# Last experts: second bias moved to the residual rows, shift placed later, rows in six slots

### What is the reference?

```python
x = _layer_norm(src + attn, ln1_g, ln1_b)
keys = (x @ router_w + router_b)[..., 0]
expert_idx = jnp.remainder(jnp.floor(keys).astype(jnp.int32), N_EXPERTS)
for e in range(N_EXPERTS):
    h = jax.nn.relu(x @ W1[e] + b1[e])
    y = h @ W2[e] + b2[e]
    ff_out = ff_out + jnp.where((expert_idx == e)[..., None], y, 0.0)
return _layer_norm(x + ff_out, ln2_g, ln2_b)
...
x = x + _L1_ffn_ref(...)
```

### What was edited?

GpSimd now adds the second bias to the residual part of the rows in the heads stage, one operation for each block, ahead of the scatter. The last stage's VectorE no longer forms `bx`; the final sum reads the residual from the loaded rows. The rows have six slots in place of four, since they are held until the final sum. The shift of a unit stands behind the next unit's bias add and the final sum of the unit before it. SyncE issues the weights of unit u first and then the rows of unit u+2, which wait for the final sum of unit u-4.

```diff
+NR = 6
-        rg = sb("rg", [P, NX, 2, RW])
+        rg = sb("rg", [P, NR, 2, RW])
-        bx = sb("bx", [P, 4, 2, D])
...
+            def residual(b):
+
+                p.wait_ge(s["xn"], b + 1)
+                nc.gpsimd.tensor_tensor(x4(b), x4(b), R("b2").unsqueeze(1).broadcast_to([P, T, D]), ALU.add
+                                        ).then_inc(F["res"], 1)
...
                 p.wait_ge(F["slot"], r + 1)
+                p.wait_ge(F["res"], round_tiles(r).stop // T)
...
                 if b > 0:
                     norm1(b - 1)
+                    residual(b - 1)
...
             dispatch(len(ROUNDS) - 2)
+            residual(B - 1)
             deviation1(B - 1)
...
+            for u in range(NX, NR):
+                rows(u, place(u))
             for u in range(NX, U1):
-                e, at = expert(u), place(u)
+                e = expert(u)
                 sp.wait_ge(s["pre"], u - NX + 1)
-                sp.wait_ge(s["ids"], u - NX + 1)
-                sp.wait_ge(s["xT_ps"], u - NX + 1)
-                rows(u, at)
                 sp.wait_ge(s["y_ps"], u - NX + 1)
                 weights(u, e)
+                r = u + NR - NX
+                if r < U1:
+                    at = place(r)
+                    sp.wait_ge(s["yo"], r - NR + 1)
+                    sp.wait_ge(s["ids"], r - NR + 1)
+                    rows(r, at)
...
-                nc.vector.tensor_tensor(bx[:, u % 4, :, :], rg[:, u % NX, :, D:2 * D],
-                                        R("b2").unsqueeze(1).broadcast_to([P, 2, D]), ALU.add)
...
-                nc.vector.tensor_tensor(yo[:, u % NX, :, :], yn[:, u % 2, :, :], bx[:, u % 4, :, :], ALU.add
+                nc.vector.tensor_tensor(yo[:, u % NX, :, :], yn[:, u % 2, :, :], rg[:, u % NR, :, D:2 * D], ALU.add
...
                     ahead(u + 1)
                 if u >= 2:
                     final(u - 2)
+                if 1 <= u <= U1:
+                    shift(u - 1)
                 if u < U1:
                     statistics(u)
-                    shift(u)
```

More of the change, by code:

```diff
@@ L1390, in rows @@
             def rows(u, at):
-                sp.dma_start(rg[:, u % NX, :, :], slots1[ds(at, PAIR), :].rearrange("(t p) w -> p t w", p=P)
-                             ).then_inc(s[f"g{u % NX}"], 16)
+                sp.dma_start(rg[:, u % NR, :, :], slots1[ds(at, PAIR), :].rearrange("(t p) w -> p t w", p=P)
+                             ).then_inc(s[f"g{u % NR}"], 16)
             sp.wait_ge(F["e_of"], 1)
@@ L1415, in turn @@
             def turn(u):
-                pe.wait_ge(s[f"g{u % NX}"], 16 * (u // NX + 1))
+                pe.wait_ge(s[f"g{u % NR}"], 16 * (u // NR + 1))
                 for t in range(2):
-                    ins = nc.tensor.transpose(bank[4 * (u % 2)][:, t * P:(t + 1) * P], rg[:, u % NX, t, 0:D], W("ident"))
+                    ins = nc.tensor.transpose(bank[4 * (u % 2)][:, t * P:(t + 1) * P], rg[:, u % NR, t, 0:D], W("ident"))
                 ins.then_inc(s["xT_ps"], 1)
@@ L1490, in ahead @@
             def ahead(u):
-                v.wait_ge(s[f"g{u % NX}"], 16 * (u // NX + 1))
+                v.wait_ge(s[f"g{u % NR}"], 16 * (u // NR + 1))
                 v.wait_ge(s[f"w{u % NX}"], 16 * (u // NX + 1))
-                nc.vector.tensor_tensor(bx[:, u % 4, :, :], rg[:, u % NX, :, D:2 * D],
-                                        R("b2").unsqueeze(1).broadcast_to([P, 2, D]), ALU.add)
-                nc.vector.tensor_tensor(pre[:, u % 2, :, :], rg[:, u % NX, :, 0:D],
+                nc.vector.tensor_tensor(pre[:, u % 2, :, :], rg[:, u % NR, :, 0:D],
                                         wx[:, u % NX, WP - D:WP].unsqueeze(1).broadcast_to([P, 2, D]), ALU.add
@@ L1536, in second_dve @@
                     final(u - 2)
+                if 1 <= u <= U1:
+                    shift(u - 1)
                 if u < U1:
                     statistics(u)
-                    shift(u)
         def second_pool(p, s):
             def numbers(u):
-                p.wait_ge(s[f"g{u % NX}"], 16 * (u // NX + 1))
+                p.wait_ge(s[f"g{u % NR}"], 16 * (u // NR + 1))
                 if u >= NI:
                     p.wait_ge(s[f"s{u % NX}"], 32 * ((u - NI) // NX + 1))
-                nc.gpsimd.tensor_copy(ids[:, u % NI, :], rg[:, u % NX, :, 2 * D]).then_inc(s["ids"], 1)
+                nc.gpsimd.tensor_copy(ids[:, u % NI, :], rg[:, u % NR, :, 2 * D]).then_inc(s["ids"], 1)
             def deviation(u):
@@ L1583, in _ @@
                 sp.dma_start(slots0[ds(half * (N // 2), N // 2), :].rearrange("(p r) d -> p (r d)", p=P),
-                             rg[:, :, :, :].rearrange("p s t w -> p (s t w)")[:, 0:N * D // (2 * P)]).then_inc(GL["fill"], 16)
+                             rg[:, 0:NX, :, :].rearrange("p s t w -> p (s t w)")[:, 0:N * D // (2 * P)]).then_inc(GL["fill"], 16)
             first_sp(sp, X0)
@@ L1603, in _ @@
             lines["vector"] = Line(v, sem("vector_done"))
-            nc.vector.memset(rg[:, :, :, 0:2 * D], 0.0).then_inc(ready, 1)
-            nc.vector.memset(rg[:, :, :, 2 * D:], float(PAD)).then_inc(ready, 1)
+            nc.vector.memset(rg[:, 0:NX, :, 0:2 * D], 0.0).then_inc(ready, 1)
+            nc.vector.memset(rg[:, 0:NX, :, 2 * D:], float(PAD)).then_inc(ready, 1)
             one_head_dve(v, A, W("bk0"), W("gauss"))
```

### What does the profiler show before the change?

How to read it: one execution, slowest core, us unless ns; L and a number is a source line. 1 busy time by engine, 2 the same in 40 slices (tenths; PEclk the granted TensorE clock), 3 DMA queues, 4 the chain that set the end, 5 groups by cost and what they waited for, 6 DMA issues and landing times.

```text
span 816.3 us, 15717 instructions
## 1 busy us (share of the span) xinstructions
PE 689.8 (84%) x5688; PEld 418.0 (51%) x5688; DVE 581.1 (71%) x1338; ACT 489.0 (60%) x1071; POOL 390.1 (48%) x419
## 2 busy tenths in 40 slices
PE   3999996399659999699999989998999898189980
PEld 2767665399627777333434343433334233179970
DVE  3568877133246774889999999999999992537772
ACT  1645542133116565179898979987898887047650
POOL 4365876500168846240343528360836035217774
PEclk9999997699869999779999999999999999589995
DMA  5899000178311002003040405140323022278730
GB/s 169 318 421 417 32 27 21 38 210 220 107 33 29 14 8 52 7 16 64 15 66 8 72 8 85 47 66 14 65 67 62 12 14 79 62 238 249 253 118 21
DMA packets 82157, 78.11 MB, mean 96 GB/s; under 512 B 54805, under 2 KB 72334, under 8 KB 79648
## 3 DMA queue, kind: packets, MB, share of 16 engines
q1 hardware_dynamic: 76992, 66.22, 29.6%
q0 software_dynamic: 4800, 9.82, 3.7%
q10 hardware_dynamic: 288, 1.06, 0.4%
HBM read 33.95 MB, written 31.68 MB: 80 GB/s over the span
## 4 chain that ended last, share of the span: by engine, by line
PE 42%; DVE 32%; issue 12%; POOL 7%; ACT 3%; DMA 3%; POOLq 0%; SPq 0%; ACTq 0%; DVEq 0%
DVE qrows L1125 25%; PE psum L366 6%; PE psum L389 5%; PE psum L991 5%; PE psum L811 4%; PE psum L823 4%; POOL out L1559 3%; PE psum L977 3%; PE psum L376 3%; ACT shared L1078 2%; PE psum L1014 2%; PE psum L353 1%; POOL slots L722 1%; PE psum L321 1%; PE psum L1019 1%
## 5 line engine op out<-in xcount | busy, mean ns | idle before, releaser
L1125 DVE TENSOR_REDUCE qrows<-psum 128x2 f16<-128x1024 f32 x256 | 295.6, 1223 | 8.8 <-PE psum L966 7.6
L1078 ACT ACTIVATE shared<-psum 128x512 f32<-128x512 f32 x512 | 268.5, 602 | 45.9 <-PE psum L977 42.7
L991 PE MATMUL psum<-shared,vh 128*32 128x256 f32 x2048 | 164.1, 400 | 0.0
L977 PE MATMUL psum<-qs,ks 32*128 32x512 f16 x512 | 145.4, 393 | 3.4 <-ACT shared L1078 3.3
L966 PE MATMUL psum<-ks,qs 32*128 32x512 f16 x512 | 102.5, 401 | 12.5 <-DVE qrows L1125 11.5
L977 PEld LDWEIGHTS psum<-qs,ks 32*128 32x128 f16 x512 | 42.0, 91 | 110.5 <-ACT shared L1078 72.5
L483 ACT ACTIVATE pr<-psum,nmax 128x512 f32<-128x512 f32 x64 | 44.1, 689 | 69.1 <-DVE nmax L587 67.7
L389 PEld LDWEIGHTS psum<-vv,pr 128*128 128x128 f32 x512 | 65.6, 192 | 21.2 <-issue 20.3
L1296 POOL TENSOR_TENSOR qT<-qT,r_all 128x512 f32<-128x512 f32 x7 | 8.9, 1271 | 137.1 <-ACT qT L1084 137.1
L991 PEld LDWEIGHTS psum<-shared,vh 128*32 128x32 f32 x2048 | 43.1, 110 | 55.2 <-issue 40.1
L389 PE MATMUL psum<-vv,pr 128*128 128x128 f32 x512 | 67.7, 276 | 0.0
(11 more groups left out here) (231 smaller groups left out, 1249.2 us busy)
## 6 DMA issues: line engine op xcount, KB each, us to landing
shared<-experts SPq DMA_DIRECT2D x35, 578.0 KB, 4.8
slots<-rg SPq DMA_DIRECT2D x17, 1040.0 KB, 26.5
rg<-slots SPq DMA_DIRECT2D x19, 260.0 KB, 3.3
x_rows<-x SPq DMA_DIRECT2D x8, 256.0 KB, 2.9
slots<-rg SPq DMA_DIRECT2D x2, 1024.0 KB, 6.3
rg<-slots SPq DMA_DIRECT2D x16, 128.0 KB, 2.5
expert_rows<-yo SPq DMA_DIRECT2D x16, 128.0 KB, 4.1
slots<-x_rows,slot_all POOLq DMA_INDIRECT x64, 2.2
```

The source lines that it names most:

```text
L977: nc.tensor.matmul(x, ks[rows, n // G % 2, n % G, c, :], qs2[rows, n % 2, :], start=True, stop=True).then_inc(s["t_full"], 1)
L991: ins = nc.tensor.matmul(MIX[32 * j:32 * j + 32, part], vh[:, n // G % 2, at:at + 32], ptm[:, m % 4, j, part], start=(n % 2 == 0 and c == ...
L1078: ins = nc.scalar.activation(ptm[:, m % 4, k % 4, :], x, ACT.Exp, scale=SCALE_H)
L1125: return nc.vector.tensor_reduce(qrows[:, n // G % 2, n % G, t, 32 * j + 24:32 * j + 57:32], pair, AX, ALU.max, negate=True)
```

### What were the times without the change?

| | |
|---|---|
| time, median of 3 runs | 816.41 us (813.75 to 817.22) |
| profiled execution: time, span | 818.2 us, 816.3 us |
| TensorE, VectorE, ScalarE, GpSimd busy | 84%, 71%, 60%, 48% of the span |
| first rows of the last stage reach TensorE | 716.16 us after the span's start |
| last statistics begin | 797.30 us |
| last scatter is issued | 806.73 us |

### What was expected?

The prediction took the last stage to be bound by SyncE's ordered loads, a weights cycle of 4.16 us for a unit against 4.00: thirteen units +2 us, about 1 us given back, so 817.5 us, range 813.0 to 821.5 us.

### Faster or slower?

New time over old: 1.0063, so slower.

The changed kernel takes 822.95 us (median of 18 runs, 819.11 to 826.42) against 817.16 us for the kernel before in the same measurement: a ratio of 1.0063, 95% interval 1.0045 to 1.0081. It is slower, outside the predicted range of 813.0 to 821.5 us.

A forecast was written before the change was run, and what follows sets the result against it.

The forecast's parts named there:

- The gain that was expected: Last stage: bias add and power wait leave VectorE's work, TensorE's 3.73 us then bounds a unit; 4 us off, about 812.3 us.
- VectorE's loop with GpSimd: Last stage: shift to shift 4.00 us, including 0.84 us waiting for GpSimd's power and 0.43 us bias add; 2.73 us without both.
- The ring through the weights: Last stage: final sum, row and weights loads, products, statistics, final sum three units on; 4.16 us for a unit against 4.00.
- The sum for the end: Last stage total: thirteen units give +2 us, about 1 us comes back; practically no change, 817.5 us.
- the ramp and the earlier shift: Last stage: these two were to give back about 1 us of the thirteen units' +2 us.
- A reading of the kernel before: Last stage, SyncE's loads before the change: weights were said to wait only for the second product; no size given.
- The strongest way to slower: Last stage: weights behind a 260 KB load land in 5.7 us, cycle 4.4 us, time 821 us; slower by over 0.5%: 0.26.
- the eight adds: Heads: GpSimd's eight residual adds were said to meet idle time there; no cost was counted.

### Why was the prediction wrong?

**Main cause.** SyncE issues its loads in program order. The change makes the rows of unit u+2 wait for the final sum of unit u-4 and puts the weights of unit u+1 behind that wait. So a weights load leaves too late, and TensorE stands still ahead of the hidden product (the first of the expert's two): 7.7 us of such waits in the last stage, none before, and a pace of 4.375 us for a unit in place of 4.00. With SyncE's old order and all the rest of the change the kernel took 810.28 us, 0.64% under the kernel before (0.39% to 0.89%); with the new order put alone into the kernel before it took 828.72 us, 1.8% over it. So the order loses all that the rest gains, and more.

With the old order the weights still stand behind a row load. What differs is one unit of age: the weights of a unit stand behind the final sum of six units back, not five, and left 7.14 us ahead of their product (762.02 to 769.16 us) in place of 5.25 us (763.25 to 768.50 us). The place of the row loads changed in the same run, and four rows were loaded at the start in place of six; no run changed the age alone.

**The gain that was expected held.** The prediction said that VectorE's loop with GpSimd sets 4.00 us for a unit, that taking the bias add (0.43 us) and the wait for the power (0.84 us) out of it would leave TensorE's 3.73 us as the bound, and that this is worth 4 us. With the old order the pace was 3.73 us and the gain 5.6 us (interval 3.2 to 7.3 us, from the ratio). How that gain divides between the bias add and the shift was not measured.

**The ring through the weights was named, but sized too small.** This is the step that failed. The prediction followed the right ring: final sum, row load, weights load, hidden product and the second product behind it, statistics, and the final sum three units on. It gave the ring 4.16 us for a unit, where 4.375 us were measured, and put the ring's first turn at nothing. Its terms, and what one turn measured:

| term | predicted, us | measured, us |
|---|---|---|
| hidden product to the start of the statistics | 3.73 | 4.01 |
| start of the statistics to the row load | 2.6 | 2.73 |
| row load to weights load | 1.14 | 1.18 |
| weights load to the hidden product three units on | 5.0 | 5.25 |
| sum, and a third of it | 12.47, 4.16 | 13.17, 4.39 |

The largest slip, 0.28 us, took a repetition interval for a latency. TensorE's 3.73 us is the distance from one hidden product to the next; the time from the start of one to the end of the product behind it and on to VectorE is 1.97 + 1.95 us and the steps between, 4.01 us. The weights' 5.0 us was the median time to landing; the product starts 0.25 us later than that. With some 13 units, 0.22 us more for each is 2.8 us.

**The sum for the end.** The prediction took 13 units at 0.16 us, 2 us in all, and let the ramp and the earlier shift give back 1 us. The starts of the statistics show what came:

| from statistics to statistics, us | before | after |
|---|---|---|
| unit 0 to unit 3 | 11.67 | 11.20 |
| unit 3 to unit 16 | 51.99 | 58.50 |
| unit 16 to unit 18 | 7.32 | 6.14 |

The thirteen units in the middle cost 6.5 us, not 2. Twelve of them took 4.375 us each on average, 4.5 us more than before in all. The first took 6.00 us, 2.0 us more. The weights of unit 5 are the first that stand behind a row load waiting for a final sum, that of unit 0; the hidden product of unit 5 waits 2.03 us for them, and the second product of unit 4 stands behind it (changed kernel, timeline):

```profile
735.07 0.42 DVE L1540 TENSOR_TENSOR yo<-yn,rg 128x256 f32<-128x256 f32 x1
...
735.69 0.38 SPq L1400 DMA_DIRECT2D rg<-slots  x1
...
737.25 0.36 SPq L1396 DMA_DIRECT2D shared<-experts  x1
...
742.39 1.97 PE L1440 MATMUL psum<-exT,shared 128*128 128x256 f32 x8 [2.03 <-DMA shared<-experts]
```

The first and the last row of the table gave back 1.65 us, more than the 1 us that was allowed. That leaves 4.9 us between the first and the last statistics, and 0.6 us came behind them. The medians differ by 5.8 us; the prediction had 1. It also counted from 816.41 us, the median of three runs; over 18 runs the kernel before has 817.16 us, so 0.75 us of the distance between 817.5 and 822.95 us come from there.

**A reading of the kernel before.** The prediction said that before, the weights waited only for the second product. They stood behind a row load there as well: late in the stage the rows left at 779.36 us and the weights 0.56 us behind them, and TensorE waited for no weights.

**The strongest way to slower** was named with the pace that came, 4.4 us, but through a weights load of 5.7 us. The median landing stayed at 5.0 us, so a slower load was not the cause. That the pace agrees is luck, and the 821 us set beside it lacked the 2.0 us of the first turn.

**The heads.** The prediction said that the eight adds meet idle time of GpSimd. Without them (and so without the second bias) the kernel took 822.14 us, a ratio of 1.0084 to the kernel before (1.0054 to 1.0114) against 1.0063 with them (1.0045 to 1.0081): no cost that can be measured.

The Trainium skill, in "DMA: Bandwidth & Descriptors", section "Rules for kernel authors", advises to issue a transfer early and wait for it late, so that its fixed cost is hidden. These runs agree: the 578 KB loads landed after 5.0 us at the median in both orders, and cost TensorE nothing when they left 7.14 us ahead of their product, 7.7 us in all when they left some 5.25 us ahead.

### What carries over to other kernels?

In a queue that issues in program order, a load inherits every wait that stands ahead of it: before lengthening the life of one buffer, ask what is queued behind the load that refills it. Write the ring that the new wait closes, divide it by the number of units that it spans, and compare that with the present pace; use latencies from start to end for its terms, not repetition intervals, and count the first turn by itself. When the ring comes out close to the pace, look for an order of the queue by which the load waits for an older event: here the rows of a unit ahead of its weights, waiting for a final sum one unit older, turned a loss of 0.63% into a gain of 0.64%.

### What did the runs show of the hardware?

Loading the register that gives the next load's address costs SyncE issue time: with the register loaded between them, two loads started 1.18 us apart (762.07 and 763.25 us after the change), and with both registers loaded ahead of the waits 0.56 us apart (779.36 and 779.92 us before).

TensorE's clock did not rise at the same point of the last stage in every profile. The stage starts after 12.2 us of waiting, at a granted clock of 0.50, which is 1.2 GHz. Stretches of the kernel before: busy us of each engine with its instructions in brackets, then granted clock, DMA share, GB/s.

```profile
722.00:724.00 2.00, 1.72 (x8) 1.54 (x9) 0.00 (x0) 0.72 (x3) 0.00 (x0) 1.00 0.97 343
```

The same stretch, and the one behind it, after the change:

```profile
722.00:724.00 2.00, 1.23 (x4) 0.73 (x3) 0.00 (x0) 1.10 (x3) 0.00 (x0) 0.50 0.96 327
724.00:727.00 3.00, 3.00 (x9) 2.26 (x8) 0.00 (x0) 0.84 (x2) 0.00 (x0) 0.50 0.87 312
```

The second unit's hidden product took 1.99 us before and 3.74 us after, 1.75 us of the 2.9 us by which the profiled executions differ ahead of the first statistics. Whether the change has a part in it is open: the product took 3.74 us in both profiled kernels that have the eight adds (the change, and the change with SyncE's old order), and 1.99 us in all three that do not. The other 1.13 us arise ahead of the last stage. Since the kernel without the adds was no faster over its runs, none of the 2.9 us is put down to the adds here.

In one of the five profiles the clock also fell again between 730 and 790 us. With the new order alone in the kernel before, the hidden product of unit 5 came after 3.19 us of waiting and took 3.15 us, at a granted clock of 0.50 from 738.8 to 740.4 us. After 2.03 us of waiting in the changed kernel the same product took 1.97 us.
